# A third buffer for rows of B, idle products at the start, and another order for the second tile's convolution and the first pair of scores

## The diff under test

The first group of loads holds x[0] and center alone; gamma and beta move to the second, and ScalarE waits for that group before affine(0). TensorE begins with three idle products on a zeroed part of y. In xp, both halves of part 0 come before both of part 1. Tile 1's convolution writes y_ps, not the banks of f_ps; its first product comes before dt, and the rest is split otherwise among spreads 2 and 3. The second half of the first four spreads reads a second copy of B's rows, which xp makes with further columns of its weights. ScalarE evacuates tile 1 and does its silu before load_parts. The ring of replicated rows of B has three buffers. In attention, the copies for images 2 and 3 wait for the first pair's; there are five idle products ahead of bias(0) for three before, and four new ones around bias(2); two qkv products come between the halves of the first score; only the border of v is zeroed.

```diff
@@ -24,7 +24,8 @@
 ROWS = 6 * N_ST + RANK
 B_ROWS, B_COLS = 3 * N_ST, L // 8
 HALF_ROWS = slice(0, B_ROWS), slice(64, 64 + B_ROWS)
-LOADS = [4, 7, 13, 8]
+B_COPIES = slice(0, N_ST), slice(4 * N_ST, 5 * N_ST)
+LOADS = [2, 9, 13, 8]
 
 
 HEADS, HD, WIN = 6, 16, 7
@@ -40,6 +41,7 @@
 G_BANKS = 2
 BN_EPS = 1e-5
 BN_VAR, BN_DONE = 3, 9
+WARM = 5
 L1_LOADS = (6, 6)
 DVE_ROWS = (4, 4, 4, 4, 4, 4)
 
@@ -96,7 +98,7 @@
 POOL_UNITS = (4, 6, 8, 14, 17, 20, 23, 26, 31, 35, 38, 44, 48, 51, 58, 62, 65, 67, 73, 76, 79, 82, 84, 88, 93, 96, 98,
               101, 104, 109, 111, 114, 117, 121, 126, 129, 132, 135, 141, 144, 147, 150, 156, 160, 162, 165, 170, 173,
               176, 178, 181, 184, 187, 189)
-B_RING, B_AHEAD, B_LOAD = 2, 4, 4
+B_RING, B_AHEAD, B_LOAD = 3, 4, 4
 SPLIT_LAGS = (2, 4, 5, 6, 8)
 
 
@@ -191,6 +193,7 @@
 
         loaded = [sem(f"loaded{i}") for i in range(4)]
         set_up = sem("set_up")
+        idle_ready = sem("idle_ready")
         a_exp = sem("a_exp")
         job_done = sem("job_done")
         left_act = sem("left_act")
@@ -233,6 +236,8 @@
             return JOBS.index(job) + 1
 
         def bank(*job):
+            if job[0:2] == ("conv", 1):
+                return y_ps[:, cols(job[2])]
             return f_ps[:, J(*job) % 2, :]
 
         def left(eng, n):
@@ -253,9 +258,8 @@
                         (column[E_HI:128, 1:2], t[name][E_LO:E_IN])]
 
             groups = [
-                [(x1[:, 0, :], t["x"][0]), (center[:, :, :], t["center"]), (norm[:, 0:1], t["gamma"]),
-                 (norm[:, 1:2], t["beta"])],
-                [(x1[:, 1, :], t["x"][1]),
+                [(x1[:, 0, :], t["x"][0]), (center[:, :, :], t["center"])],
+                [(norm[:, 0:1], t["gamma"]), (norm[:, 1:2], t["beta"]), (x1[:, 1, :], t["x"][1]),
                  (conv_w_rows.rearrange("p j e -> p (j e)"), t["conv_w"].to_broadcast([C, TAPS * E_IN])),
                  (w_in, t["W_in"][:, 0:E_IN]), (w_z[:, :], t["W_in"][:, E_IN:])] + both(conv_b, "conv_b"),
                 [(w_x[:, 0, :], t["W_xproj"][0:E_LO]), (w_x[0:E_HI, 1, :], t["W_xproj"][E_LO:E_IN]),
@@ -336,7 +340,8 @@
                 s = (2 * PAD - j if d else j) + th * HALF
                 out = bank("conv", tile, th)
                 if j == 0:
-                    free(J("conv", tile, th))
+                    if tile != 1:
+                        free(J("conv", tile, th))
                     pe.wait_ge(normalised, (i if kind == "L" else 2 * i + 1) + 1)
                 if kind == "L":
                     mm = pe.matmul(out, w_taps[:, j, 0:E_LO], xn[:, i, s:s + HALF], start=(j == 0),
@@ -432,8 +437,9 @@
                     pe.wait_ge(scanned, k - 1)
                 if k < EARLY_UNITS:
                     for th in range(2):
-                        mm = pe.matmul(bu[:, k % 2, cols(th)], pick_f[0:N_ST, n:n + 1].to_broadcast([N_ST, 128]),
-                                       dbc[0:N_ST, 0, cols(th)], start=True, stop=True)
+                        rows = B_COPIES[th]
+                        mm = pe.matmul(bu[:, k % 2, cols(th)], pick_f[rows, n:n + 1].to_broadcast([N_ST, 128]),
+                                       dbc[rows, 0, cols(th)], start=True, stop=True)
                     mm.then_inc(spread, 1)
                     return
                 for th in range(2):
@@ -449,6 +455,8 @@
                 tile, n = divmod(k, N_ST)
                 d = TILE_ORDER[tile][2]
                 f_before = sum(1 for i in range(tile) if TILE_ORDER[i][2] == 0)
+                if k == 0:
+                    left(pe, J("conv", 1, 1))
                 if n == 0 and tile:
                     if TILE_ORDER[tile - 1][2] == 0:
                         pe.wait_ge(y_copied, f_before)
@@ -476,6 +484,9 @@
                 if k < UNITS - 1:
                     mm.then_inc(summed, 1)
 
+            pe.wait_ge(idle_ready, 1)
+            for n in (HALF, HALF, 128):
+                pe.matmul(bu[:, 0, 0:n], y[:, 0, 0:128], y[:, 0, 0:n], start=True, stop=True)
             pe.wait_ge(loaded[0], 16 * LOADS[0])
             for name, b in FIRST[0:4]:
                 if name == "cen" and b == 1:
@@ -488,17 +499,20 @@
                     for j in range(TAPS):
                         conv_job(tile, th, j)
             pe.wait_ge(loaded[2], 16 * LOADS[2])
-            for th in range(2):
-                for part in range(2):
+            for part in range(2):
+                for th in range(2):
                     xp_job(0, 0, th, part)
+            conv_job(1, 0, 0)
             for th in range(2):
                 dt_job(0, th)
             for k in range(2):
                 spread_b(k)
-            for th in range(2):
-                for j in range(TAPS):
-                    conv_job(1, th, j)
-                spread_b(2 + th)
+            for j in range(1, TAPS):
+                conv_job(1, 0, j)
+            for half in range(2):
+                for j in range(2 * half, 2 * half + 2):
+                    conv_job(1, 1, j)
+                spread_b(2 + half)
             pe.wait_ge(set_up, 4)
             pe.wait_ge(loaded[3], 16 * LOADS[3])
             for k in range(UNITS):
@@ -685,6 +699,7 @@
                 variance_left(0, th)
             for th in range(2):
                 center_left(1, th)
+            act.wait_ge(loaded[1], 16 * LOADS[1])
             affine(0)
             for th in range(2):
                 variance_left(1, th)
@@ -711,10 +726,10 @@
             decay(2)
             store_parts(0, 0)
             decay(3)
-            conv_left(1, 0)
+            for th in range(2):
+                conv_left(1, th)
+            silu(1)
             load_parts(0, 0)
-            conv_left(1, 1)
-            silu(1)
             for k in range(UNITS):
                 copy_y(k)
                 copy_b(k + 1)
@@ -781,6 +796,7 @@
                 nc.gpsimd.tensor_tensor(b_rep[:, i % B_RING, :], b_rep[:, i % B_RING, :], u[:, tile % 2, :],
                                         ALU.mult).then_inc(b_times_u, 1)
 
+            nc.gpsimd.memset(y[:, 0, 0:HALF], 0.0).then_inc(idle_ready, 1)
             rest(0)
             lowest(0)
             for k in range(UNITS):
@@ -1085,6 +1101,7 @@
             sp.wait_ge(padded, 1)
             load_weights(first, loaded[0])
             put_x4(0)
+            sp.wait_ge(x4_in[0], 128)
             put_x4(1)
             load_weights(second, loaded[1])
             put_x4(2)
@@ -1152,10 +1169,10 @@
                                    stop=True)
                 mm.then_inc(job_done, 1)
 
-            def score(p):
+            def score(p, halves=range(2)):
 
                 pe.wait_ge(x4_in[p % 3], 16 * 8 * (p // 3 + 1))
-                for th in range(2):
+                for th in halves:
                     if p >= 1:
                         pe.wait_ge(sc_out, 2 * (p - 1) + th + 1)
                     taps = [(w_up, 128, 0, dx) for dx in DX_ORDER] + [(w_low, 96, 4, dx) for dx in reversed(DX_ORDER)]
@@ -1192,7 +1209,7 @@
                     mm.then_inc(job_done, 1)
 
             pe.wait_ge(early.loaded, 16 * len(early.loads))
-            for th in range(3):
+            for th in range(WARM):
                 pe.matmul(sc_ps[0:C, th % 2, :], qkv_w[:, 0:C], x1[:, 0, 0:HALF], start=True, stop=True)
             pe.wait_ge(bn_step, BN_DONE)
             bias(0)
@@ -1201,11 +1218,16 @@
             bias(1)
             for th in range(2):
                 four(th)
-            bias(2)
+            for th in range(WARM - 1):
+                pe.matmul(sc_ps[0:C, th % 2, :], qkv_w[:, 0:C], x1[:, 0, 0:HALF], start=True, stop=True)
+                if th == 1:
+                    bias(2)
+            pe.wait_ge(loaded[0], 16 * L1_LOADS[0])
+            score(0, (0,))
             for i in range(2, 4):
                 qkv(0, i)
-            pe.wait_ge(loaded[0], 16 * L1_LOADS[0])
-            for p in range(PAIRS):
+            score(0, (1,))
+            for p in range(1, PAIRS):
                 score(p)
                 if p % 3 == 1 and p // 3 + 1 < B:
                     for i in range(4):
@@ -1261,6 +1283,11 @@
                             .then_inc(sc_stored[p % 2][th], 16)
                     if p % 2 == 0 and p and th == 0 and (p - 1) % 3 != 1:
                         exps(p // 2 - 1)
+                    if p == 0 and th == 0:
+                        act.wait_ge(left_dve, 3)
+                        act.wait_ge(zeroed, 4)
+                        for i in range(2, 4):
+                            qkv(0, i)
 
             def exps(j):
                 n = WIN * DVE_ROWS[j]
@@ -1290,9 +1317,7 @@
             act.wait_ge(left_dve, 2)
             for th in range(2):
                 four(th)
-            act.wait_ge(left_dve, 3)
-            for i in range(2, 4):
-                qkv(0, i)
+            act.wait_ge(x4_in[0], 128)
             put_image(act, 3)
             for p in range(PAIRS):
                 store_scores(p)
@@ -1338,8 +1363,11 @@
```

(8 more changed lines are left out.)

## The computation

```python
# layer 0, per sequence (4 images x 2 directions), 192 inner channels, 16 states
xr = silu(causal_conv4(layernorm(x) @ W_in[:, :192]) + conv_b)
dbl = xr @ W_xproj                      # 6 rows for dt, 16 for B, 16 for C
dt = softplus(dbl[:, :6] @ W_dt + b_dt)
h_t = exp(dt_t * A) * h_(t-1) + dt_t * xr_t * B_t
y_t = sum_n h_t[n] * C_t[n]             # then + xr * D, * silu(z), @ W_out
# layer 1
q, k, v = split(conv1x1(batchnorm(x), qkv_w))
attn = softmax(conv7x7(concat(q * scale, k), dm_w) + dm_b + rel_bias)
x1 = x + conv1x1(sum_k attn[k] * patch_k(v), proj_w)
out = x1 + conv1x1(gelu(conv1x1(x1, c1_w)), c2_w)
```

## The kernel as it stood

| what | value |
|---|---|
| time, median of three | 1086.63 us |
| profiled execution: time, span | 1085.63 us, 1083.8 us |
| busy: PE, DVE, ACT, POOL | 92%, 82%, 48%, 81% |
| busy from 200 to 400 us, of 200: PE, DVE, POOL | 185.42, 184.33, 189.85 us |
| first unit's scan begins | 44.20 us |
| GpSimd's waits for a row of B by DMA, 85 to 680 us | 4.2 us in all |
| last scan's product, first product of layer 1 | 689.07 us, 697.17 us |
| first score product | 712.56 us |
| score products (L1168) on the chain that ended last | 22% of the span |
| granted TensorE clock, 0 to 27, 27 to 54, 54 to 81, 81 to 108 us | 1.00, 0.85, 0.83, 1.00 |

### Its profile

How to read it: one execution, slowest core, us unless ns; L and a number is a source line. 1 busy time by engine, 2 the same in 40 slices (tenths; PEclk the granted TensorE clock), 3 DMA queues, 4 the chain that set the end, 5 groups by cost and what they waited for, 6 DMA issues and landing times. The chain is left out here.

```text
span 1083.8 us, 9611 instructions
## 1 busy us (share of the span) xinstructions
PE 994.9 (92%) x3226; PEld 354.7 (33%) x3226; DVE 884.8 (82%) x579; ACT 515.1 (48%) x556; POOL 882.5 (81%) x371
## 2 busy tenths in 40 slices
PE   7999998989999998999998879889999999999478
PEld 2333333333333332333332323334333333333122
DVE  1379998989999988999999999800679798989982
ACT  5576757686786654568666656120303013011212
POOL 0279998989999989899999999500598989999990
PEclk9889999999999989999998999999999999999779
DMA  3446588655678867786668875285987896955102
GB/s 93 127 153 228 211 212 197 187 189 201 219 191 208 221 203 201 171 213 228 207 211 215 204 238 196 69 202 81 183 117 124 163 145 139 167 95 78 34 0 83
DMA packets 122300, 179.02 MB, mean 165 GB/s; under 512 B 68240, under 2 KB 83068, under 8 KB 122252
## 3 DMA queue, kind: packets, MB, share of 16 engines
q1 hardware_dynamic: 113420, 169.34, 62.7%
q10 hardware_dynamic: 8832, 9.09, 3.1%
HBM read 152.90 MB, written 12.02 MB: 152 GB/s over the span
## 5 line engine op out<-in xcount | busy, mean ns | idle before, releaser
L771 POOL TENSOR_TENSOR hc<-h,c_rep 128x1024 f32<-128x1024 f32 x191 | 446.5, 2365 | 24.9 <-DVE h L826 14.9
L826 DVE TENSOR_TENSOR_SCAN h<-a,bu 128x1024 f32<-128x1024 f32 x192 | 434.1, 2280 | 21.4 <-ACT bu L666 9.0
L472 PE MATMUL y_ps<-hc,ident 128*128 128x512 f32 x768 | 377.7, 618 | 2.6 <-POOL hc L771 1.2
L656 ACT ACTIVATE a<-dt,a_neg 128x1024 f32<-128x1024 f32 x192 | 217.3, 1142 | 102.3 <-DVE h L826 95.9
L472 PEld LDWEIGHTS y_ps<-hc,ident 128*128 128x128 f32 x768 | 143.1, 194 | 202.9 <-issue 178.5
L1313 POOL TENSOR_TENSOR prod_p<-vw,at 128x3584 f32<-128x3584 f32 x18 | 130.3, 7240 | 77.9 <-ACT at L1268 76.6
L813 DVE TENSOR_TENSOR bu<-bu,u 128x1024 f32<-128x1024 f32 x138 | 167.0, 1210 | 15.4 <-PE bu L442 9.7
L1168 PE MATMUL sc_ps<-x,w_up 128*64 128x480 f32 (+3 forms) x672 | 141.0, 570 | 0.9 <-DMA x<-qk 0.9
L781 POOL TENSOR_TENSOR b_rep<-b_rep,u 128x1024 f32<-128x1024 f32 x54 | 127.7, 2364 | 11.8 <-DMA b_rep<-bc_d 11.5
L1168 PE MATMUL sc_ps<-x,w_low 96*64 96x480 f32 (+6 forms) x672 | 136.6, 556 | 0.0
L1256 ACT ACTIVATE sc<-sc_ps,rel 128x512 f32<-128x512 f32 x24 | 16.5, 688 | 222.6 <-PE sc_ps L1168 222.6
(11 more groups left out here) (129 smaller groups left out, 774.2 us busy)
## 6 DMA issues: line engine op xcount, KB each, us to landing
c_rep<-bc_d SPq DMA_DIRECT2D x128, 512.0 KB, 4.3
c_rep<-bc_d SPq DMA_DIRECT2D x128, 256.0 KB, 4.9
b_rep<-bc_d SPq DMA_DIRECT2D x38, 512.0 KB, 5.7
vw<-v_d SPq DMA_DIRECT2D x24, 532.0 KB, 8.9
x<-qk SPq DMA_DIRECT2D x66, 140.0 KB, 4.5
b_rep<-bc_d SPq DMA_DIRECT2D x32, 256.0 KB, 5.8
scores_d<-sc ACTq DMA_DIRECT2D x48, 98.0 KB
at<-scores_d SPq DMA_DIRECT2D x48, 98.0 KB, 4.6
```

The costliest lines, as they stand in the source:

```text
L472: mm = pe.matmul(y_ps[:, cols(th)], ident[:, :], hc[:, k % HC_RING, cols(th)], start=(n == 0 and d == 0), stop=(n == N_ST - 1))
L656: nc.scalar.activation(a[:, k % A_RING, :], dt[:, tile % 2, :], ACT.Exp, scale=a_neg[:, kind_of(tile), n:n + 1]).then_inc(exp_done, 1)
L771: nc.gpsimd.tensor_tensor(hc[:, k % HC_RING, :], h[:, k % H_RING, :], c_rep[:, k % C_RING, :], ALU.mult).then_inc(hc_done, 1)
L826: nc.vector.tensor_tensor_scan(scan_order(h[:, k % H_RING, :], d), scan_order(a[:, k % A_RING, :], d), scan_order(bu[:, k % 2, :], d), 0.0 ...
```

## On the chip

New time over old: 0.9886, so faster.

The changed kernel took 1073.01 us (median of four runs, 1072.09 to 1074.05), 0.9886 of the kernel before, with a 95% interval of 0.985 to 0.9922. Against these last two the gain is some 11 to 12 us, and whether it is over 1% lies inside the interval. The ratios, with their 95% intervals, are of fast runs alone, and they differ from the quotients of the medians by up to 0.004.

What follows compares the result with a forecast made beforehand. VectorE and GpSimd were taken to bound the kernel nearly without gaps from about 72 to 680 us, then TensorE's score products in attention. 3.5 + 5.5 + 1 - 0.6 = 9.4 us won gave 1077 us, range 1069 to 1084.

Steps and rivals of the forecast that it cites:

- Within 1%: Whole kernel: time within 1% of the kernel before, given a chance of 0.56.
- faster by over 1%: Whole kernel: over 1% faster than the kernel before, given a chance of 0.40.
- The way to the first scan: Start: 2.5 us from load wait and faster first products, about 1 us from an earlier product for dbc's second copy; 3.5 us.
- the wait for the load: Start: first product waits until 5.33 us for beta's load; two loads in the first group take off 1 us.
- The first scans: Early scans: VectorE's waits of 1.93 and 3.61 us and GpSimd's of 5.08 us should go; 5.5 us won.
- GpSimd's wait of 5.08 us for a row of B: Early scans: the row's load had to wait for a buffer; the wait should go with a third buffer.
- the rival: Fifth unit: third buffer's early load collides with B's parts, VectorE still waits, attention loses 2 us; 1089 us, no separate chance.
- The steady part: Steady scans: B rows make GpSimd wait only 4.2 us in all; 1 us won from there.
- Attention: Layer 1: score begins near 711.2 us instead of 712.56, but two qkv products of 1.98 us follow; net 0.6 us lost.
- the two small terms: Steady scans, 1 us won from GpSimd's waits for B rows; attention, 0.6 us lost net.

Runs made afterwards that it cites:

- these last two: The kernel before, unchanged, run again beside the follow-up experiments: medians of 1083.81 us (23 runs) and 1084.91 us (19 runs).

## Review

### Why the prediction came out near the time, and which steps failed

The main cause of the measured gain is the start of the first layer, up to the sixth scan. With the whole start changed, but two buffers for rows of B and the old attention, the kernel took 1076.29 us, 0.9929 of the kernel before (0.9896 to 0.9962), so about 7.7 us were won; with everything changed but the start it took 1080.96 us, 0.9979 (0.9942 to 1.0015). In the profiles the sixth scan begins at 60.1 to 64.3 us with the new start and at 69.9 to 74.3 with the old. Some 3 us of that lie ahead of the first scan, and 5.8 us between the first and the fourth, where VectorE no longer waits for the spread of B. The forecast was 9.4 us less than 1086.63, or 1077 us. Measured were 1073.01 us and a ratio of 0.9886: 13.6 us less than 1086.63, and 11 to 12 less than the medians of 23 and 19 runs of the kernel before. So the time lay in the range and the gain was put somewhat low. "Within 1%" was held likelier than "faster by over 1%"; the ratio fell just beyond 1%, with 0.990 inside its interval.

**The way to the first scan, 3.5 us forecast: some 3 us, though the first pair of profiles shows 0.08.** The first real products are faster with the idle products ahead of them, 1.88 to 2.83 us in four profiles for 3.73. But they begin at 4.89 to 5.32 us for 5.33, right behind the idle products, so the wait for the load, put at 1 us, gave 0.4 at best. In the profiled execution of the changed kernel the granted clock then stood at 0.50 from 14.7 to 21.5 us, and the first tile's 16 convolution instructions took 9.61 us for 7.11. In two other profiles with the new start the clock stayed at 1.00 and the first scan began at 41.60 and 41.64 us, where the old start, also without a fall until after 40 us, had 44.20 and 44.14: 2.5 us. With a fall early on, the old start had 47.0 us and the new 43.6 and 44.1: about 3 us. The Trainium skill says in "TensorE: Matmul & The Clock Gate", section "What's actually happening", that the chip's view of TensorE's activity runs freely and isn't aligned with the kernel's start, so that the moment of a change of clock differs from run to run; these runs agree, as one and the same start of the first layer had its first scan at 41.60 to 44.12 us.

**The first scans, 5.5 us forecast as the smaller of what VectorE and GpSimd can win: the size was near, the reason half right.** From the first to the fourth scan the way took 10.54 or 10.55 us in all four profiles with the new start, and 16.30, 16.30 and 18.00 with the old: 5.8 us, about VectorE's two waits of 1.93 and 3.61 us for the spread of B. The step named their cause, eight convolution products ahead of each spread, and that was half of it: with only the convolution moved the way took 13.60 us, 2.7 less, and that kernel's time of 1082.64 us (0.9979, 0.9942 to 1.0017) doesn't resolve a gain. The other half goes with the granted clock, which the step left out: with only the convolution moved, the ten of its instructions ahead of the third spread ran mostly at the lower level and took 7.28 us, and with the whole start they took 4.56 at full clock, 2.7 us less. Which other part of the start keeps the clock up is open. One part was not seen at all: xp writes B's rows a second time, the two halves of a spread read different rows, and a spread of an early unit took 1.13 us for 1.98, both at full clock. "TensorEngine Tiling (Array Packing)" of the Trainium skill, section "Key Properties", says that different tiles of the array can load weights and multiply in parallel; the two durations agree with that. Up to the sixth scan the profiles show more, 18.5 to 20.2 us for 25.7 to 27.6.

That GpSimd's wait of 5.08 us for a row of B also had to go was wrong; by its own rule, the smaller of the two, the term would have been this 5.1 us, and 5.5 is what VectorE's waits add up to. With three buffers alone it went and VectorE's two waits stayed, with a ratio of 0.9985 (0.9952 to 1.0018); with the whole change but two buffers the way to the sixth scan took 19.17 us, inside the 18.5 to 20.2. The wait lay off the path. Nor did the rival come, an early load that makes the fifth unit wait for its parts of B: no profile with three buffers has TensorE waiting for stored parts between 40 and 85 us.

**The steady part, 1 us forecast for the third buffer: a size that the times can't tell from zero, and another wait than the one named.** GpSimd's waits for rows of B, from which the 1 us was taken, hardly changed, 3.1 us for 4.2 between 85 and 680 us. What changed is a wait of TensorE for stored parts of B. It took 1.92 to 3.78 us near 429 us in three of four profiles with two buffers and cost VectorE 1.32 to 4.32 us behind it, and it is in none of four with three. With the new start, three buffers were 2.3 and 2.8 us faster than two, and alone they were 0.3 us slower, within the scatter of the runs. The 7.3 us that the first pair of profiles shows in this stretch are not the buffer's in the main: with all else changed and two buffers one execution took 607.5 us there and with three 609.5, and over eight profiles it was 607.5 to 616.8 us with two and 609.5 to 611.4 with three, the kernel before being the longest.

The prediction also had no term for the granted clock: 23 runs of the kernel before went from 1078.48 us at a mean clock of 0.968 to 1092.05 at 0.957, and the changed kernel's four had 0.969 to 0.974. The mean clock alone isn't the gain: with the change but the old attention it was 0.960 to 0.967, as in the kernel before, and the time 1073.98 us; with the change but the old start it was 0.962 to 0.973, and the time 1080.96.

**Attention, 0.6 us lost by forecast: right in sign for the pair, wrong in general.** The step took it that the first pair's copies, alone, would land by 710 us, 12.8 us after layer 1's first product, and that the score would begin 1.4 us sooner. They landed 14.7 us after it, for 15.3 before: from their issue to the score 7.5 us, before 7.8. So the score began 0.6 us sooner, and the stretch behind it, which now holds two qkv products, took 1.74 us more, a loss of 1.14 us. But the profile before happened to have the full clock at that place. In five profiles with the old start of attention the way from its first product to the first score took 15.39, 15.48, 17.67, 18.27 and 18.27 us, the three long ones at a mean granted clock of 0.62 to 0.65; with the new one 14.79, 14.79 and 14.81 us, each at 1.00. From the first product to the end that is 387.6 to 387.8 us, against 386.6 to 390.9. The idle products, whose last two the forecast counted as a cost, probably hold the clock up; they were not tested apart from the rest of the new start. In the times none of it is resolved: the change without its attention part took 1073.98 us, 0.9873 (0.9827 to 0.9919).

That the sum came out near is owed to two terms of about the right size, 3.5 and 5.5 us, and to some luck: of the waits behind them one gave less than half of its 1 us and another was no cost at all, what the higher clock gave made up for it, and the two small terms were taken from the wrong places.

### What to carry to other kernels

Where an engine takes its instructions in order, look for short products that the next unit waits for behind bulk work that nobody waits for yet. Here, taking eight convolution products apart and into a free bank won 2.7 us by itself, and 5.8 us together with a second copy of B and a start that kept the clock up, while taking away a wait of 5.08 us on GpSimd alone won nothing that the runs resolve. When a pair of profiles shows a gain in a stretch that the change barely touches, take more profiles before explaining it: here 7.3 us of 11.8 in one pair stood in a stretch that took 616.8 us in that one execution and 607.5 to 614.0 in seven others. See which of a kernel's runs was profiled, and compare stages between runs that have the same granted clock there.

### What was not expected of the hardware

The same kernel before differed by 13.6 us between runs (1078.48 to 1092.05), and the slower runs mostly had the lower mean clock of TensorE (0.957 for the slowest, 0.968 for the fastest), although VectorE and GpSimd carry the long stage. Behind a wait of TensorE of 2.06 us at 11 to 15 us the granted clock fell to half in two of four profiles, and during one of 3.78 us it fell at 428.3 us; the next products were then late for VectorE. It also fell without such a wait: in the four profiles with one copy of B it went down at 41.2 to 45.2 us, after TensorE had been busy without a gap for 2.1 us and more, in the end with dt's products on 6 rows and the first spreads on 16. Five idle products instead of three, with four more later, went with a clock of 1.00 over the start of attention in all three profiles that had them, and it fell in three of the five that had not.
